# The block quantiser's multiplication by the reciprocal on GpSimd, and a plan laid out for it

### What is the reference?

```python
def fp4_quant_dequant(x):                 # blocks of 16 along the last dim
    scale = jnp.max(jnp.abs(xb), axis=-1, keepdims=True) / 6.0
    scale = jnp.maximum(scale, jnp.float32(1e-12))
    xn = xb / scale
    idx = jnp.searchsorted(_MID, jnp.abs(xn))
    q = _GRID[idx] * jnp.sign(xn) * scale
...
x = _layernorm(x + attention(x))
gate, y = fp4_linear(x, w_gate), fp4_linear(x, w_up)
x = _layernorm(x + fp4_linear(silu(gate) * y, w_down))
```

### What was edited?

Step 3 of the row quantisers q0 and q1 is no longer a VectorE instruction with two multiplications (by a constant just under one and by the reciprocal of the block scale), but a GpSimd multiplication by the reciprocal alone. So that the quotient stays under the bound, VectorE now makes a second, slightly larger scale in step 1 (one more small instruction), and the reciprocal is taken of that. Step 3 waits for step 2 from VectorE, and step 4 on VectorE waits for GpSimd. The weight quantiser stays as it was. The plan has new estimates for steps 1 and 3, new leans, a lean by engine for steps of the last pair, and another order of the last pair's long groups: 4, 7, 6, 5 in place of 6, 7, 4, 5. The leans of the feed-forward and of the last pair changed; those of the pairs before it did not.

```diff
--- before.py
+++ after.py
@@ -35,11 +35,12 @@
 HALF_MAGIC = 1.5 * 2 ** 22
 EXPONENT = 0x7F800000
 BELOW_ONE = 1.0 - 2.0 ** -23
+ABOVE_ONE = 1.0 + 2.0 ** -22
 QSTEPS = 7
-SHORT, LONG, LAST_LONG = [0, 1, 2, 3], [4, 5, 6, 7], [6, 7, 4, 5]
+SHORT, LONG, LAST_LONG = [0, 1, 2, 3], [4, 5, 6, 7], [4, 7, 6, 5]
 SEQUENCE = [(0, g) for g in SHORT]
 for _p in range(LAST):
     for _pair in zip(LONG, SHORT):
@@ -111,20 +112,22 @@
-LEAN = {"ycopy": -1000, "S": -300, "turn0": -75, ("pcopy", "DVE"): 100, "e1": 300, "turn1": -150, "P": -150,
...
+LEAN = {"ycopy": -1000, "S": -300, "turn0": 150, ("pcopy", "DVE"): 100, "P": -150, "silu": -300, "tc0": -1000,
...
+        ("end", "vcopy", "DVE"): 300, "up": 150, "ln0b": 150, ("end", "pcopy", "DVE"): 300, ("end", "R"): -1000,
...
@@ -137,8 +140,8 @@
 def feed_forward_steps(steps):
     v, a, pl, pe = ("DVE",), ("ACT",), ("POOL",), ("PE",)
-    big = [880, 180, 430, 900, 525, 900, 900]
-    small = [414, 175, 248, 460, 400, 450, 450]
+    big = [880, 300, 430, 900, 525, 900, 900]
+    small = [414, 290, 248, 460, 400, 450, 450]
     for x, g in enumerate(LAST_ORDER):
         def old(name, d, *rest):
             return [(name, x - d) + rest] if x >= d else []
@@ -151,7 +154,7 @@
             if s == 5:
                 steps[("e0", x)] = Step(a, 390, [last], 0)
                 after.append(("e0", x))
-            steps[("q0", x, s)] = Step(v, small[s], after, 6)
+            steps[("q0", x, s)] = Step(pl if s == 3 else v, 620 if s == 3 else small[s], after, 0 if s == 3 else 6)
             last = ("q0", x, s)
         steps[("fin0", x)] = Step(pl, 600, [last] + old("turn0", 1), 0)
         steps[("turn0", x)] = Step(pe, 300, [("fin0", x)] + old("up", 2, 1), 0, (("tc0", x),), "full")
@@ -167,7 +170,7 @@
             if s == 5:
                 steps[("e1", x)] = Step(a, 760, [last], 0)
                 after.append(("e1", x))
-            steps[("q1", x, s)] = Step(v, big[s], after, 4)
+            steps[("q1", x, s)] = Step(pl if s == 3 else v, 1480 if s == 3 else big[s], after, 0 if s == 3 else 4)
             last = ("q1", x, s)
         steps[("fin1", x)] = Step(pl, 1450, [last], 0)
         for t in range(GT):
@@ -356,6 +359,8 @@
             st = steps[it]
             phase = {0: "start", LAST: "end"}.get(it[1]) if it[0] in ATTENTION else None
             lean = LEAN.get((phase, it[0]), LEAN.get(it[0], 0))
+            if it[0] in ATTENTION:
+                lean += LEAN.get((it[0], it[2]), 0)
             turns = it[0] in ("S", "T") and it[0] != last_half
             if st.freed_by:
                 freers = ring[max(0, len(ring) - RING):len(ring) - RING + len(st.freed_by)] if len(ring) >= RING - 1 else []
@@ -371,7 +376,7 @@
                     start += CHANGE[e]
                 elif turns:
                     start += TURN
-                key = (start + lean + LEAN.get((it[0], e), 0) + (HOLD[e] if changes else 0), st.rank, start)
+                key = (start + lean + LEAN.get((it[0], e), 0) + LEAN.get((phase, it[0], e), 0) + (HOLD[e] if changes else 0), st.rank, start)
                 if best is None or key < best[0]:
                     best = (key, it, e)
         (_, _, start), it, e = best
@@ -551,6 +556,7 @@
         rstd_ready = [sem(f"rstd_ready{w}") for w in range(2)]
         normed = sem("normed")
         quant_step = [sem(f"quant_step{w}") for w in range(3)]
+        units_ready = [sem(f"units_ready{w}") for w in range(2)]
         on_grid = [sem(f"on_grid{w}") for w in range(3)]
         quantised = [sem(f"quantised{w}") for w in range(3)]
         stored = [sem(f"stored{k}") for k in range(2)]
@@ -732,6 +738,13 @@
                                              ALU.mult, ALU.mult)
                 ins.then_inc(rstd_ready[w], 1)
+            def to_units(w, q, src, a, top, n):
+                pool.wait_ge(quant_step[w], 5 * q + 4)
+                pool.tensor_tensor(a.rearrange("p (b k) -> p b k", k=BLK), src.rearrange("p (b k) -> p b k", k=BLK),
+                                   top.unsqueeze(2).to_broadcast([P, n // BLK, BLK]),
+                                   ALU.mult).then_inc(units_ready[w], 1)
             def finish(w, q, dst, a, scale, n):
                 pool.wait_ge(on_grid[w], q + 1)
                 pool.tensor_tensor(dst.rearrange("p (b k) -> p b k", k=BLK), a.rearrange("p (b k) -> p b k", k=BLK),
@@ -748,6 +761,11 @@
                         row_scales(*it[1:])
                     elif it[0] in ("rs0", "rs1"):
                         rsqrt(int(it[0][2]), it[1], LAST_ORDER[it[1]])
+                    elif it[0] == "q0":
+                        to_units(0, it[1], zn[it[1] % 3].rearrange("p t c -> p (t c)"), units0, amax[0][:, :], GQ)
+                    elif it[0] == "q1":
+                        to_units(1, it[1], hid[FF_BUFFER[it[1]]].rearrange("p t c -> p (t c)"), units1, amax[1][:, :],
+                                 GT * FF)
                     elif it == ("finw", 0):
                         finish(2, 0, wgu_n.rearrange("p n c -> p (n c)"), w_units, w_qscale, 6 * C)
                     elif it == ("finw", 1):
@@ -912,8 +930,13 @@
                 def blocks(t):
                     return t.rearrange("p (b k) -> p b k", k=BLK)
-                if st in (1, 2, 3, 4):
+                rows = w < 2
+                if st in (1, 2, 3, 4) and not rows:
                     dve.wait_ge(quant_step[w], 5 * q + st)
+                elif st in (1, 2):
+                    dve.wait_ge(quant_step[w], 5 * q + 2 * st - 1)
+                elif st == 4:
+                    dve.wait_ge(units_ready[w], q + 1)
                 elif st == 6:
                     dve.wait_ge(quant_step[w], 5 * q + 5)
                 if st == 0:
@@ -922,6 +945,11 @@
                     if q > 0:
                         dve.wait_ge(quantised[w], q)
                     ins = dve.tensor_scalar(scale, top, 1.0 / FP4_MAX, 1e-12, ALU.mult, ALU.max)
+                    if rows:
+                        ins.then_inc(quant_step[w], 1)
+                        ins = dve.tensor_scalar(top, top, ABOVE_ONE / FP4_MAX, 1e-12 * ABOVE_ONE, ALU.mult, ALU.max)
                 elif st == 2:
                     ins = dve.reciprocal(top, scale)
                 elif st == 3:
```

### What did one profiled run look like?

The page is one execution under the profiler, slowest core; times in us unless marked ns, Lnnn a source line. Parts: engine busy times, 40 slices in busy tenths (PEclk is TensorE's granted clock), DMA queues, the critical chain, the costliest instruction groups (busy, mean ns, idle before and its releaser), DMA issues.

```text
span 889.1 us, 25238 instructions
## 1 busy us (share of the span) xinstructions
PE 855.1 (96%) x10041; PEld 559.2 (63%) x10041; DVE 679.0 (76%) x1395; ACT 674.2 (76%) x1991; POOL 454.4 (51%) x816
## 2 busy tenths in 40 slices
PE   9999999999999999999999999999999999998964
PEld 5476567765776567665776566656776565766743
DVE  4897766796779966787668766797758889797883
ACT  4888887688768887688768887687768888777542
POOL 1274684407941297348440296307952666618623
PEclk9999999999999999999999999999999999999986
DMA  3000000000000000000000000000000000000000
GB/s 101 7 6 2 2 2 1 14 2 2 2 14 2 1 2 3 14 1 1 3 14 1 2 2 3 14 1 2 2 4 2 2 2 1 8 2 8 7 13 18
DMA packets 10115, 6.46 MB, mean 7 GB/s; under 512 B 784, under 2 KB 10000, under 8 KB 10000
## 3 DMA queue, kind: packets, MB, share of 16 engines
q1 hardware_dynamic: 10000, 4.85, 1.9%
HBM read 3.75 MB, written 1.05 MB: 5 GB/s over the span
## 4 chain that ended last, share of the span: by engine, by line
PE 88%; DVE 5%; POOL 3%; ACT 2%; issue 1%; POOLq 0%; ACTq 0%; DVEq 0%
PE ring L1056 28%; PE y_ps L1099 25%; PE ring L1081 17%; PE ring L1026 7%; PE ring L1113 3%; PE ring L1038 3%; ACT probs L794 2%; DVE negmax L885 1%; PE ring L1197 1%; PE ring L1177 1%; POOL probs L723 1%; PE ring L1185 1%; PE ring L1064 1%; POOL rstd L727 1%; POOL x_lat L737 1%
## 5 line engine op out<-in xcount | busy, mean ns | idle before, releaser
L794 ACT ACTIVATE probs<-ring,negmax 128x512 f32<-128x512 f32 (+3 forms) x640 | 389.0, 631 | 62.6 <-DVE negmax L888 52.0
L723 POOL TENSOR_SCALAR probs<-probs,scales 128x512 f32<-128x512 f32 (+3 forms) x576 | 359.9, 650 | 2.5
L888 DVE TENSOR_REDUCE negmax<-ring 128x1 f32<-128x512 f32 (+3 forms) x568 | 303.0, 599 | 23.6 <-PE ring L1056 20.6
L1056 PE MATMUL ring<-k_low,qT 64*128 64x512 f32 (+3 forms) x896 | 211.2, 576 | 3.4 <-ACT probs L794 1.7
L876 DVE COPY turned<-ring 128x512 f32<-128x512 f32 (+1 forms) x287 | 171.5, 652 | 47.6 <-PE ring L1081 47.4
L1099 PE MATMUL y_ps<-turned,v_low 128*64 128x256 f32 (+1 forms) x1664 | 197.2, 375 | 0.0
L1081 PE MATMUL ring<-ident,probs 64*128 64x64 f32 x4352 | 160.3, 225 | 6.7 <-issue 4.1
L1081 PEld LDWEIGHTS ring<-ident,probs 64*128 64x128 f32 x4352 | 147.6, 139 | 22.5 <-issue 17.3
L767 ACT COPY turned<-ring 128x512 f32<-128x512 f32 (+1 forms) x289 | 144.0, 573 | 17.5 <-PE ring L1081 17.1
L703 POOL TENSOR_TENSOR rowsum<-factor,rowsum 128x8 f32<-128x8 f32 (+2 forms) x48 | 10.4, 216 | 277.3 <-ACT factor L803 277.1
L1099 PEld LDWEIGHTS y_ps<-turned,v_low 128*64 128x64 f32 x1664 | 112.3, 137 | 54.5 <-issue 9.5
(11 more groups left out here) (111 smaller groups left out, 695.9 us busy)
## 6 DMA issues: line engine op xcount, KB each, us to landing
resid<-in_L_attn_x_dram SPq DMA_DIRECT2D x2, 512.0 KB, 4.7
out_dram<-ffn SPq DMA_DIRECT2D x8, 128.0 KB, 1.8
w_qp<-in_L_attn_w_q_dram SPq DMA_DIRECT2D x8, 64.0 KB, 2.4
w_kp<-in_L_attn_w_kv_up_dram SPq DMA_DIRECT2D x8, 64.0 KB, 2.7
w_vp<-in_L_attn_w_kv_up_dram SPq DMA_DIRECT2D x8, 64.0 KB, 2.6
w_op<-in_L_attn_w_out_dram SPq DMA_DIRECT2D x8, 64.0 KB, 2.1
ffn<-in_L_ffn_w_down_dram SPq DMA_DIRECT2D x1, 176.0 KB, 2.5
ffn<-in_L_ffn_w_gate_dram SPq DMA_DIRECT2D x1, 128.0 KB, 2.5
```

The costliest lines, as they stand in the source:

```text
L723: pool.tensor_scalar(row, row, by, 1.0, ALU.mult, ALU.mult).then_inc(rows_scaled, 1)
L794: act.activation(probs_of(g, t, h, a, m), banks[bank_of(use, h)][:, 0:m], ACT.Exp, bias=negmax[:, g, t, h, c:c + 1], scale=1.0, accum_out= ...
L888: ins = dve.tensor_reduce(negmax[:, g, t, h, c:c + 1], banks[bank_of(use, h)][:, 0:m], AX.X, ALU.max, negate=True)
L1056: ins = pe.matmul(into[h][:, 0:m], qT[rows, i * P:(i + 1) * P], keys(p, rows, a, m), start=True, stop=not end)
```

### How fast was the old version?

| | before |
|---|---|
| median of 3 runs (lowest to highest) | 890.79 us (890.26 to 892.75) |
| profiled execution, span | 890.9 us, 889.1 us |
| mean granted TensorE clock | 0.988 |
| TensorE busy | 855.1 us (96%) |
| VectorE busy | 679.0 us (76%) |
| ScalarE busy | 674.2 us (76%) |
| GpSimd busy | 454.4 us (51%) |
| the chain that ended last | PE 88%, DVE 5%, POOL 3%, ACT 2% |

### What was expected?

TensorE was taken to bound the kernel until about 840 us, then the last three groups' feed-forward queued on VectorE. The multiplication's terms about cancel and the group order nets about 5 us: 886 us, range 880 to 892.

### What happened to the run time?

The edit hardly moved the run time (+0.42%).

The kernel after took 894.6 us (median of 6 runs, 894.42 to 895.61), the kernel before in the same comparison 891.41 us. The ratio is 1.0042 with a 95% interval of 1.0031 to 1.0052: about 3.7 us slower, where 886 us was forecast.

What follows compares the result with a forecast made beforehand.

Steps and rivals of the forecast that it cites:

- TensorE bounds the kernel until the last addition: Whole kernel: TensorE bounds it until about 840 us; the last three groups' feed-forward remains, held in VectorE's queue.
- the multiplication's own terms cancel: Last three groups: VectorE's relief and the longer chains through GpSimd were said to about cancel.
- 3 us of relief for VectorE: Last three groups: about 4.2 us off VectorE, less some 0.2 us for each of six small instructions.
- 2 to 3 us of longer chains: Last three groups: GpSimd's slower multiplication, small instruction and hops lengthen chains, if each is bound by its own chain.
- queue behind row scaling: Last groups' chain: in-order GpSimd holds step 3 behind group 6's row scaling; about 894 us, slower given 0.12.
- the plan's small waits: Last groups' chain: small waits come out badly, the alternative way to about 894 us; slower given 0.12.
- one quantisation less behind 840 us: After 840 us: order 4, 7, 6, 5 brings two additions earlier, so less crowds there; at best 9 us.
- half of 9 us: Around 840 us: the same matmuls fill TensorE earlier, giving back half of the group order's 9 us.

### Why was the prediction wrong?

The kernel after is 3.7 us slower (ratio 1.0042, 1.0031 to 1.0052); about 5 us faster was forecast.

**Main cause: the orders at the end of the new plan.** The groups enter the feed-forward one after the other, at places 0 to 7, and the last 30 us are the second quantiser, q1, of places 5 to 7 with the product behind it (down) and the second norm. There the new plan puts steps of place 5's second norm ahead of place 6's chain on three engines, where the plan of the kernel before has them behind it: VectorE does place 5's norm statistics ahead of step 5 of place 6's q1, GpSimd place 5's rsqrt ahead of place 6's last multiplication, ScalarE place 5's norm ahead of the copies of place 6's transposed rows. An engine takes its steps in order, so a chain step that is ready waits for a norm that nobody needs yet. With those three put back as in the kernel before, and nothing else changed, the kernel after took 891.56 us beside 890.53 us for before (ratio 1.0009, 1.0000 to 1.0019): 2.9 of the 3.7 us are gone (1.0042 less 1.0009, times 891 us). Its last addition of attention to the residual came at 845.35 us against 845.62 us, and the stretch behind it took 44.8 us against 47.3 us, at the same granted clock (0.62 from 860 to 889 us in both). The new orders with the old quantiser on VectorE took 893.71 us, 3.3 us above before, so most of the loss is there without the multiplication's move; with the three put back too it took 889.71 us beside 890.53 us.

The three holds show themselves one after the other. In the kernel after the statistics held step 5 of place 6 for 1.4 us, the rsqrt place 6's last multiplication for 0.3 us and the norm the copies not at all, as TensorE came later still. With the statistics moved (893.89 us) the rsqrt held the multiplication for 2.2 us. With the rsqrt moved as well (893.53 us) TensorE waited 2.25 us for the copies behind the norm, and 0.83 us once they stood ahead of it. No kernel had the third order alone put back, so how much of the 2.9 us each is worth is open. The Trainium skill, "Perfetto Trace Analysis", section "Tensor Engine Instruction (MATMUL, LD_WEIGHTS)", states that ACT, DVE and GPSIMD are strict FIFO; the trace agrees, as statistics that waited 3.15 us held step 5 of place 7, which was ready at 874.6 us, until 877.73 us.

**Right: TensorE bounds the kernel until the last addition, and a chain through the other engines after it.** In the kernel after TensorE was busy for 98% of the time up to its last addition at 845.62 us, and for 17.07 of the 29 us from 860 us.

**Right in its parts, but the sum left out the queue: the multiplication's own terms cancel.** The prediction set 3 us of relief for VectorE against 2 to 3 us of longer chains. GpSimd took 1.394 us for 704 columns and 0.675 us for 256 where VectorE had taken 0.914 and 0.499 us, and the second scale 0.17 us. In the last three places the relief paid: with places 0 to 4 on VectorE and the last three on GpSimd the kernel took 892.47 us, with all on VectorE 893.71 us. The cost lay in the places ahead of them, in the stretch before the last addition, which the sum did not count: with places 0 to 4 on GpSimd the addition came at 845.62 us, without at 843.39 us. There GpSimd also scales attention's rows, and TensorE waited 2.23 us for place 2's last multiplication, which was ready at 818.2 us and began at 821.91 us behind row scaling; with places 0 to 4 on VectorE the same wait was 1.1 us. By one trace of each, some 0.9 of the 2.2 us are TensorE's clock behind that wait: another kernel with the same orders up to there, but no drop of the clock, had its last addition at 844.71 us. In the orders with the end put back, the move costs 1.9 us (891.56 against 889.71 us); in the orders of the kernel before, without a new plan, it cost 8.8 us (899.25 against 890.46 us). The 2.9 us of the end orders and the 2 us of places 0 to 4 are together more than the 3.7 us lost, so the rest of the new plan gained something; no kernel had just these two put back. The prediction had named this queue behind row scaling as the way to be slower, and the plan's small waits beside it, with about 894 us, and gave them 0.12. That its number for this case is near the 894.6 us measured is in part luck, as the larger part came from the orders and not from the queue that it put first.

**Wrong: the new group order leaves one quantisation less behind 840 us, worth half of 9 us.** This was the term that made the forecast faster, and it came to nothing. Place 5 was added to the residual 7.6 us earlier (814.22 against 821.86 us), but its norm ran at the same time, and three quantisations of 704 columns crowded behind 840 us as before. ScalarE in order of time, kernel after and then kernel before, the norm of place 5:

```profile
829.80 0.88 ACT L839 ACTIVATE x_lat<-resid,nbias,rstd 128x128 f32<-128x128 f32 x2 [1.46 <-PE ring L1225]
```
```profile
829.75 0.88 ACT L821 ACTIVATE x_lat<-resid,nbias,rstd 128x128 f32<-128x128 f32 x2 [1.13 <-PE ring L1197]
```

It writes one of three buffers (`zn`) and so waits for the down product of place 2, three places back, which ended at about 829.7 us in both. The bias that the norm needs was ready at 819.3 us in the kernel after and at 828.5 us in the kernel before. So the head start fell on a buffer that was not free: 10 us of it were spent waiting. Whether a fourth buffer would have turned it into time was not measured. The kernel's own wait on the down product of place x - 3 stands in the source, and the prediction does not mention it. What the group order is worth by itself, with all else kept, was not measured: another order lays all the others out anew.

**Wrong: the plan was taken as neutral.** The prediction weighed the multiplication and the group order, and put the rest of the new leans, as small waits, at nothing in its sum. The runs show 2.9 us for three orders of the new plan, the largest single term.

### What carries over to other kernels?

When work moves between engines and a planner lays out every order anew, run the two apart: old orders with the new placement, new orders with the old one. Then read the last chain step by step for a step that was ready and stood behind one that waited; then look again after each one is mended, since here the wait moved on to the next: with one or two of them mended about 1 us came back at most, with all three 2.9 us. And before an earlier start is counted as a gain, look up which buffer it writes and who must let go of it: here a group that was added 7.6 us earlier had its norm at the same time as before.

### What did the runs show of the hardware that was not expected?

**A short VectorE step stands still while GpSimd multiplies.** In the kernel after, from the order in time of GpSimd and of VectorE:

```profile
811.34 1.39 POOL L744 TENSOR_TENSOR ffn<-ffn,amax 128x704 f32<-128x704 f32 x1 [0.79 <-DVE amax L954]
```
```profile
811.57 1.19 DVE L947 TENSOR_SCALAR qscale<-amax 128x16 f32<-128x16 f32 x1
...
844.47 0.18 DVE L947 TENSOR_SCALAR qscale<-amax 128x16 f32<-128x16 f32 x1 [0.55 <-POOL x_lat L750]
```

A step of 16 columns, 0.18 us when GpSimd is idle as in the last row, took 1.19 us and ended at 812.76 us, as GpSimd's instruction ended at 812.73 us. The same happened at 835.23 us (1.18 us). The mean of this step over the six groups from 740 us is 0.607 us after and 0.268 us before; in the kernel before too it was longer beside GpSimd's row scaling (0.65 us at 759.61 us). The Trainium skill, "SBUF — State Buffer", section "Who interferes with whom", says that VectorE and GpSimd share a port pair that one instruction holds exclusively to its end; these rows agree. So part of the relief of VectorE is taken back.

**The same wait of TensorE does or does not cost its clock.** TensorE after its wait for place 2's last multiplication, in the kernel after and then in the one with only the norm statistics of the last groups moved, whose orders up to there are the same:

```profile
823.43 1.51 PE L1213 MATMUL ring<-ident,ffn 128*128 128x128 f32 x6 [2.23 <-POOL ffn L750]
824.74 0.63 PE L1198 MATMUL ring<-ident,x_lat 128*128 128x128 f32 x2
825.31 1.77 PE L1127 MATMUL y_ps<-turned,v_low 128*64 128x256 f32 x8
```
```profile
823.74 0.85 PE L1216 MATMUL ring<-ident,ffn 128*128 128x128 f32 x6 [2.20 <-POOL ffn L753]
824.42 0.38 PE L1201 MATMUL ring<-ident,x_lat 128*128 128x128 f32 x2
824.73 1.08 PE L1130 MATMUL y_ps<-turned,v_low 128*64 128x256 f32 x8
```

After waits of 2.23 and 2.20 us the first ran these matmuls largely at the lower level (1.2 of 2.4 GHz; granted clock 0.83 from 820 to 830 us), the second at the full one (granted clock 1.00). The three groups of matmuls took 3.91 us against 2.31 us, a difference of 1.6 us. The Trainium skill, "TensorE: Matmul & The Clock Gate", section "What's actually happening", says that the clock follows how busy the engine has been of late; the drop behind the idle stretch agrees, and that an equal stretch had none shows that the wait's length alone does not tell.
